# Layer-0 fields, rearrangement and opening of a cross-network kernel moved, with padded copies in DRAM

## The edit

The x0 copy for the next slot moves from step 4 to step 9 of the slot. The transposition of a block's embeddings moves ten steps ahead for blocks 2 to 15 (for block 1 only its second part moves, by one step later), and the lookups' steps move with it. The rearrangement and the copies are issued at the end of the slot before the block's last, for blocks from 2 on, and a wait for the copies is kept for each quarter. In the opening, `x_rep` and `x_rot` are loaded straight from `scratch`, the latter in seven transfers over two queues. The copies lie 42.5 KB apart in place of 40 KB. The steps of the tower move by some steps.

```diff
-XR0_AT = LAST[0] + 2
+XR0_AT = STEPS - 2
...
-X_AT = (-2 * STEPS + 7, -2 * STEPS + 9)
-TOP_AT = (5 * STEPS + 2, 5 * STEPS + 5, 5 * STEPS + 8, 6 * STEPS + 1, 6 * STEPS + 4)
+
+COPY_PAD = 640
+TOP_AT = (5 * STEPS + 2, 5 * STEPS + 5, 6 * STEPS + 3, 6 * STEPS + 6, 6 * STEPS + 9)
 SIDE_LAG = 2
-END = SLOTS * STEPS + 3 * STEPS
+END = SLOTS * STEPS + 4 * STEPS
...
+def x_steps(n):
+
+    first = 4 * STEPS * n - 2 * STEPS
+    return (first + 7, first + 10) if n == 1 else (first - 3, first)
+
...
 def lookup_steps(n):
-    begin, end = 4 * STEPS * n + X_AT[1] - 4 * STEPS + 5, 4 * STEPS * n + X_AT[0] - 3
-    begin = max(begin, 2)
+    begin, end = x_steps(n - 1)[1] + 4 if n > 1 else 2, x_steps(n)[0] - 4
     return [begin + f * (end - begin) // F0 for f in range(F0)]
...
-        copies = nc.dram_tensor("copies", (BT, DQ, 2 * COPIES, T12 * C), FP32, kind="Internal").ap()
+        copies = nc.dram_tensor("copies", (BT, DQ, 2 * COPIES, T12 * C + COPY_PAD), FP32, kind="Internal").ap()
...
+        def first_rot(queue, tiles):
+
+            queue.wait_ge(x_out, 16 * X_WRITES)
+            rows = scratch[0]
+            for t in tiles:
+                windows = bass.AP(tensor=rows.tensor, offset=rows.offset + t * D * 128,
+                                  ap=[[D * 128, F0], [T0 * D * 128, 3], [1, C]])
+                queue.dma_start(x_rot[0:3 * F0, t], windows).then_inc(rot_in, 16)
...
-            def copy_rows(n):
+            def by_block(n):
+                return scratch[n].rearrange("(r q e) s -> r q (e s)", q=DQ, e=DQ)
+
+            def order_rows(n):
                 sp.wait_ge(x_out, (n + 1) * 16 * X_WRITES)
-                rows = scratch[n].rearrange("(r q e) s -> r q (e s)", q=DQ, e=DQ)
-                sp.dma_start(rows_dram[n].rearrange("q r c -> r q c"), rows).then_inc(rows_out, 16)
-                for q in range(DQ):
-                    for a in range(2):
-                        half = rows[a * T12:(a + 1) * T12, q].unsqueeze(0).to_broadcast([COPIES, T12, C])
-                        to = copies[n, q, a * COPIES:(a + 1) * COPIES].rearrange("k (t c) -> k t c", c=C)
-                        sp.dma_start(to, half).then_inc(copies_out, 16)
+                sp.dma_start(rows_dram[n].rearrange("q r c -> r q c"), by_block(n)).then_inc(rows_out, 16)
+
+            def copy_rows(n, q):
+                for a in range(2):
+                    half = by_block(n)[a * T12:(a + 1) * T12, q].unsqueeze(0).to_broadcast([COPIES, T12, C])
+                    to = copies[n, q, a * COPIES:(a + 1) * COPIES, 0:T12 * C].rearrange("k (t c) -> k t c", c=C)
+                    sp.dma_start(to, half).then_inc(copies_out[q], 16)
...
-                if g % 4 == 0 and c == 0:
-                    sp.wait_ge(copies_out, (g // 4 + 1) * 16 * 2 * DQ)
+                if c == 0:
+                    sp.wait_ge(copies_out[g % 4], (g // 4 + 1) * 16 * 2)
...
             x_to_scratch(0)
-            copy_rows(0)
+            sp.wait_ge(x_out, 16 * X_WRITES)
             load_rep(0)
-            load_rot(0)
-            load_x(0, 0)
-            load_x(0, 1)
+            first_rot(sp, range(T0 // 2))
+            copy_rows(0, 0)
+            order_rows(0)
+            for c in range(2):
+                load_x(0, c)
+            for q in range(1, DQ):
+                copy_rows(0, q)
             for g in range(SLOTS):
+
+                if g == 3:
+                    order_rows(1)
+                    for q in range(DQ):
+                        copy_rows(1, q)
                 if g % 4 == 3:
                     load_dense(g // 4)
                 if g + 1 < SLOTS:
-                    if (g + 1) % 4 == 0:
-                        copy_rows((g + 1) // 4)
                     load_rep(g + 1)
                     load_rot(g + 1)
+                if g % 4 == 2 and 2 < g and g + 2 < SLOTS:
+                    x_to_scratch((g + 2) // 4)
                 load_x(g, 2)
                 load_x(g, 3)
                 if g + 1 < SLOTS:
...
                     load_x(g + 1, 0)
                     load_x(g + 1, 1)
                 if g % 4 == 2 and g + 2 < SLOTS:
-                    x_to_scratch((g + 2) // 4)
-                    if (g + 2) // 4 + 1 < BT:
-                        load_ids((g + 2) // 4 + 1)
+                    n = (g + 2) // 4
+                    if n == 1:
+                        x_to_scratch(1)
+                    else:
+                        order_rows(n)
+                        for q in range(DQ):
+                            copy_rows(n, q)
+                    if n + 1 < BT:
+                        load_ids(n + 1)
             sp.wait_ge(y_free, 16 * BT)
...
             x_side(0, 1, 2)
+            first_rot(act, range(T0 // 2, T0))
             copy_x0(0)
```

More of the change, by code:

```diff
@@ L99, in instance @@
     return sum(has_chunk(s) for s in range(t + 1) if s % STEPS in LAST.values()) - 1
-SIDES = sorted([(4 * STEPS * n + at, "x", n, i) for n in range(BT) for i, at in enumerate(X_AT) if n > 0]
+def x_steps(n):
+    first = 4 * STEPS * n - 2 * STEPS
+    return (first + 7, first + 10) if n == 1 else (first - 3, first)
+SIDES = sorted([(at, "x", n, i) for n in range(1, BT) for i, at in enumerate(x_steps(n))]
                + [(4 * STEPS * n + at, "top", n, i) for n in range(BT) for i, at in enumerate(TOP_AT)])
@@ L200, in build @@
         rows_out = sem("rows_out")
-        copies_out = sem("copies_out")
+        copies_out = [sem(f"copies_out{q}") for q in range(DQ)]
         rep_in = sem("rep_in")
@@ L253, in load_rep @@
                     sp.wait_ge(x0_ready, g)
[L254 to L257, removed]
+                if g == 0:
+                    rows = by_block(0)[0:F0, 0]
+                else:
+                    if g % 4 == 0 or g == 1:
+                        sp.wait_ge(rows_out, (g // 4 + 1) * 16)
+                    rows = rows_dram[g // 4, g % 4, 0:F0]
+                sp.dma_start(x_rep[0:3 * F0], rows.unsqueeze(1).to_broadcast([F0, 3, C])).then_inc(rep_in, 16)
             def load_rot(g):
-                if g > 0:
-                    sp.wait_ge(mult_s, chunks((g - 1) * STEPS + LAST[0]))
+                sp.wait_ge(mult_s, chunks((g - 1) * STEPS + LAST[0]))
                 rows = rows_dram[g // 4, g % 4]
@@ L517, in multiply @@
                     if t % STEPS == 0:
-                        dve.wait_ge(rot_in, (g + 1) * 16)
+                        dve.wait_ge(rot_in, (g + T0) * 16)
                         dve.wait_ge(x0_ready, g + 1)
```

## The program it belongs to

```python
e = stack([tbl_f[ids[:, f]] for f in range(39)], axis=1)   # (2048, 39, 16) fp32
x0 = xk = e
for idx, (W, b) in enumerate(params):                        # W: (39, 39 or 64, 128)
    z = relu(einsum('bhd,bkd,hks->bsd', x0, xk, W) + b[None, :, None])
    if idx != 2:
        xk, d = z[:, :64, :], z[:, 64:, :]
        direct.append(d)
    else:
        direct.append(z)
z = sum(concatenate(direct, axis=1), axis=-1)                # (2048, 256)
h = maximum(concatenate([z, dense_ctx], axis=1) @ W_top1 + b_top1, 0.0)
h = maximum(h @ W_top2 + b_top2, 0.0)
y = h @ W_top3
```

## Where the time went without the edit

| | before |
|---|---|
| time, median of 3 runs | 2944.17 us |
| time of the profiled execution | 2939.91 us |
| span in the profile | 2938.1 us |
| TensorE busy | 2488.2 us (85%) |
| VectorE busy | 2331.4 us (79%) |
| GpSimd busy | 2053.8 us (70%) |
| ScalarE busy | 1430.9 us (49%) |
| main DMA queue, share of 16 engines | 71.8% |
| TensorE busy in 730 to 770 us (a block boundary) | 26.46 of 40 us |
| TensorE busy in 690 to 730 us | 38.32 of 40 us |
| first multiplication of layer 0 | after a wait of 69.5 us for `x_rot` |

### Profiler output for the unedited kernel

How to read it: one execution, slowest core, us unless ns; L and a number is a source line. 1 busy time by engine, 2 the same in 40 slices (tenths; PEclk the granted TensorE clock), 3 DMA queues, 4 the chain that set the end, 5 groups by cost and what they waited for, 6 DMA issues and landing times.

```text
span 2938.1 us, 26498 instructions
## 1 busy us (share of the span) xinstructions
PE 2488.2 (85%) x8848; PEld 1652.4 (56%) x8848; DVE 2331.4 (79%) x1747; ACT 1430.9 (49%) x1689; POOL 2053.8 (70%) x1812
## 2 busy tenths in 40 slices
PE   0587979889797997979899797897979979798998
PEld 0354656556565665656566465564646656565665
DVE  1487979789787987979789697887969877797896
ACT  0254545455444554545455454554545454454554
POOL 6377859587685867859587685766858667595555
PEclk9999989999898999989999898998989989899998
DMA  3777787777776787787787688777787786877771
GB/s 101 205 181 189 182 200 182 192 186 187 184 174 185 184 187 194 183 199 182 196 194 178 172 194 187 175 172 178 182 195 180 190 185 154 201 181 195 193 172 36
DMA packets 120042, 527.94 MB, mean 180 GB/s; under 512 B 21312, under 2 KB 47056, under 8 KB 79392
## 3 DMA queue, kind: packets, MB, share of 16 engines
q1 hardware_dynamic: 99904, 521.08, 71.8%
q0 software_dynamic: 19968, 5.15, 2.1%
q10 hardware_dynamic: 32, 0.01, 0.0%
HBM read 518.29 MB, written 57.68 MB: 196 GB/s over the span
## 4 chain that ended last, share of the span: by engine, by line
PE 47%; DMA 19%; DVE 10%; POOL 9%; issue 7%; SPq 6%; ACT 2%; POOLq 0%; DVEq 0%; ACTq 0%
PE z L628 16%; PE z L644 10%; PE z L637 9%; PE z L638 9%; DMA x_rep<-rows_dram 8%; DMA xs<-copies 7%; DVE prod L533 5%; POOL low L345 5%; SPq L249 4%; DVE low L549 3%; POOL emb L332 3%; DMA scratch<-x_t 3%; DVE pp L541 2%; ACT high L466 1%; PE side L609 1%
## 5 line engine op out<-in xcount | busy, mean ns | idle before, releaser
L345 POOL TENSOR_TENSOR low<-prod,high 128x512 fp32r<-128x512 f32 x1024 | 1297.3, 1291 | 688.1 <-ACT high L466 672.9
L549 DVE TENSOR_TENSOR low<-pp,high 128x1024 fp32r<-128x1024 f32 x512 | 623.4, 1218 | 234.0 <-ACT high L470 233.6
L470 ACT ACTIVATE high<-pp 128x1024 fp32r<-128x1024 f32 x512 | 525.5, 1026 | 490.4 <-DVE pp L541 487.3
L466 ACT ACTIVATE high<-prod 128x1024 fp32r<-128x1024 f32 x512 | 542.6, 1060 | 367.6 <-DVE prod L533 349.4
L332 POOL DMA_INDIRECT emb<-in_tbl,ids_sb x624 | 595.8, 955 | 169.9 <-issue 141.2
L637 PE MATMUL z<-high,w2h 128*128 128x512 f32 x1024 | 520.8, 509 | 183.5 <-ACT high L466 183.5
L533 DVE TENSOR_TENSOR prod<-xa,y 128x1536 f32<-128x1536 f32 x256 | 447.7, 1749 | 100.6 <-PE z L628 86.9
L637 PE MATMUL z<-high,w1h 128*128 128x512 f32 x1024 | 520.7, 508 | 0.0
L533 DVE TENSOR_TENSOR prod<-xs,y 128x1536 f32<-128x1536 f32 x256 | 447.4, 1748 | 40.1 <-DMA xs<-copies 34.4
L628 PE MATMUL z<-prod,w0f 128*128 128x512 f32 x896 | 403.2, 596 | 40.4 <-DVE prod L533 40.4
L638 PE MATMUL z<-high,w2l 128*128 128x512 f32 x1024 | 418.3, 408 | 0.0
(11 more groups left out here) (44 smaller groups left out, 1911.8 us busy)
## 6 DMA issues: line engine op xcount, KB each, us to landing
xa<-copies SPq DMA_DIRECT2D x128, 1280.0 KB, 18.0
xs<-copies SPq DMA_DIRECT2D x128, 1280.0 KB, 11.0
x_rot<-rows_dram SPq DMA_DIRECT2D x64, 1638.0 KB
copies<-scratch SPq DMA_DIRECT2D x128, 320.0 KB
x_rep<-rows_dram SPq DMA_DIRECT2D x64, 234.0 KB
emb<-in_tbl,ids_sb POOLq DMA_INDIRECT x624
rows_dram<-scratch SPq DMA_DIRECT2D x16, 480.0 KB, 4.4
scratch<-x_t SPq DMA_DIRECT2D x16, 256.0 KB, 5.0
```

What stands on the lines that cost most here:

```text
L345: ins = nc.gpsimd.tensor_tensor(low[:, k % RING_L, i], prod[:, k % RING_S, nf + i], high[:, k % RING_H, i].bitcast(FP32), ALU.subtract)
L466: nc.scalar.activation(high[:, k % RING_H, 0:np_], prod[:, k % RING_S, nf:nf + np_], ACT.Copy).then_inc(high_p, 1)
L470: nc.scalar.activation(high[:, k % RING_H, np_:np_ + nd], pp[:, 0:nd], ACT.Copy).then_inc(high_d, 1)
L549: nc.vector.tensor_tensor(low[:, k % RING_L, np_:np_ + nd], pp[:, 0:nd], high[:, k % RING_H, np_:np_ + nd].bitcast(FP32), ALU.subtract).th ...
```

## Forecast, written ahead of the run

TensorE was taken to bound the kernel between block boundaries. From 2944 us, 183 (old wait) and 12 (opening) came off and 494 (new ids wait) was added: 3243 us, forecast as 3240, 8 times in 10 between 3130 and 3310.

## On the chip

Run time went up by 13.7%.

The changed kernel takes 3342.68 us (median of 4 runs, 3337.13 to 3344.53) against 2940.2 us of the kernel before in the same comparison: a ratio of 1.1367, 95% interval 1.1339 to 1.1395. It is 13.7% slower. The profiled execution has a span of 3335.3 us against 2938.1.

A forecast was written before the change was run, and what follows sets the result against it.

The forecast's parts named there:

- That the new wait outweighs the old one: At block boundaries: 494 us added by waiting for ids against 183.5 us removed; slower by over 0.3% given 0.88.
- The size of the new stall: TensorE, left only step 4's high part while GpSimd waits for ids, loses some 38 us at 13 blocks: 494 us.
- The two parts of the queue ahead of the ids: In SyncE's queue ids land after xa loads, 18.6 us, and rearrangement and copies, about 22: some 40 after step 6's multiplication.
- The whole of the old wait taken away: At 15 boundaries TensorE's idling behind ScalarE, whose x0 copy waits for x_rep, goes entirely: 183.5 us.
- The forecast's rival: Ids land ahead of queued megabytes or the queue drains faster; GpSimd waits under 15 us: about 2750 us; faster 0.10.
- The opening: The opening skips the copies too; of TensorE's first wait for VectorE, 40.4 us, 12 us are taken off.
- The sum: Whole kernel: 2944 - 183 - 12 + 494 = 3243 us.
- The padding: Wider spacing of the copies alters no count of bytes and was given nothing.

## Looking back

### Why the direction was right and the time was not

The forecast was 3240 us, between 3130 and 3310; measured were 3342.68 us. The mechanism was right, and the size of one term of the sum was off: the stall of TensorE for ids was put at 38 us a block and measured 43.7 to 45.9.

The main cause of the loss is one small transfer at the wrong place. GpSimd waits for the ids of a coming block at step 4 of a slot's 11, before its low part of that step (the remainder of the rounded products, which TensorE contracts last), and the change issues these ids behind four loads, the rearrangement and eight copies in the same queue. The wait for ids cost GpSimd 605.4 us, and TensorE stood still for 583.8 us in 13 stalls. With only the ids moved ahead of those transfers the kernel took 2894.56 us in place of 3342.68, a difference of 448 us that is more than the whole loss. With the queue's order left as it is, and GpSimd's lookups and its wait for the ids 12 steps later, it took 3027.24 us.

- **That the new wait outweighs the old one:** right. The kernel was forecast slower with a chance of 0.88, and is 13.7% slower.
- **The size of the new stall:** this term failed. It was put at 38 us for each of 13 blocks, 494 us in all; the 13 stalls of the trace add up to 583.8 us, 90 more. At one boundary TensorE stood idle for 44.53 us. The ids landed 37 us after the multiplication of step 6 ended (798.3 to 835.7 us), near the 40 that were assumed. The wrong step was that TensorE finishes its high part (the rounded products) of step 4 "about as that multiplication ends". It finished at 793.8 us, 4.5 us before, since VectorE still had both products of step 6 and a low part to do (794.17 to 798.32 us); and after the landing GpSimd needs 2.5 us for the low part before TensorE can go on. Restarted, TensorE had a granted clock of 0.50 in the first 4 us (the 1.2 GHz level; it was 1.00 before it went idle), and four matmuls took 2.08 us that had taken 1.07.
- **The two parts of the queue ahead of the ids:** the split was put at 18.6 us for the loads and 22 for the rearrangement and copies. With the ids ahead of the copies but behind the loads the kernel took 3139.78 us, so the second part is worth 15.6 us a block, and the ids landed some 22 us after the multiplication of step 6 (770.2 to 792.5 us). So the second part was put too high and the first too low, and it is by luck that their sum came near the 37 us. The Trainium skill states, in "DMA: Bandwidth & Descriptors", section "Queues, rings and completion order", that each DMA engine takes the descriptors of a ring in order, and that a completion increment lands only after that engine's earlier writes. The traces agree: ids of 19.5 KB landed 20.4 us after their issue right behind the four loads, and 5.1 us after it in the kernel before, where the last large load had been issued some 18 us earlier.
- **The whole of the old wait taken away (183.5 us):** right as a row of the trace, where TensorE no longer waits behind ScalarE for `x_rep`; as a worth of the change it was wrong, and the stall hid it. With the ids ahead, the kernel was only 49 us faster than before (2894.56 against 2943.37), not 195: TensorE's waits behind VectorE's low part were 193.4 us (28.5 of them in the opening), against 22.9 before, so most of the old wait had come back in another place. VectorE waited 233.3 us for `xs`, against 34.4 before. In the kernel before, the eight copies also went out ahead of `xs` loads, but some 23 us after the four loads ahead of them; now they go out right behind the loads, and at one boundary the next `xs` load took 24.4 us to land while the DMA engines were busy all the time. When the copies were also issued a quarter at a time in four slots, VectorE's wait fell to 51.0 us and the kernel took 2753.23 us. The forecast's rival, 2750 us if the ids cost nothing, names the time that needs both mends. Which of the two moves freed `x_rep`, the x0 copy five steps later or the copies issued earlier, no run tells apart.
- **The opening (12 us taken off):** this term failed too, by 15 us. The first layer-0 matmul started at 79.04 us in place of 96.88, but that of slot 1 at 138.57 in place of 135.64. In both kernels VectorE then stood idle until the first `xs` load had landed, and its first multiplication with `xs` started at 124.95 us in place of 122.01. The 18 us won before it were spent in that wait (25.2 us in place of 6.2). That `xs` landed no earlier since six copies lie ahead of it is likely but wasn't tested.
- **The sum:** 90 us of the stall and 15 of the opening come to 105, close to the 103 between forecast and measurement, but only because terms that the forecast didn't have come near cancelling. Between the two traces TensorE's shorter waits for GpSimd's low parts rose from 98.4 to 141.0 us, and 29 us of waits behind VectorE came after the copies of blocks 1 and 15 (16.2 and 12.8, in place of some 17 us of short ones before), where no stall for ids hid the wait for `xs`. Against that, its waits for `x_t` fell from 32.3 to 0.8 us, and its busy time from 2488.2 to 2461.3; the cause of the latter is open.
- **The padding (given nothing):** right. With the copies 40 KB apart again the kernel took 3348.95 us, 0.2% from the changed kernel.

### What to carry to other kernels

When a producer's work is moved ahead on one queue, look at each transfer that then lies behind it, small ones first, and at the step at which its reader waits; a reader that waits before unrelated work in its own order stops that work too. Work out a stall from the moment at which the starved engine has run dry to the moment at which the first missing operand is made, not from issue to landing. And bulk transfers of several uses are better issued in the portions in which they are used: here the same bytes in quarters were worth 141 us.

### What the runs showed that was not expected

The issue of a transfer can take long when much is queued. SyncE needed 7.49 us to issue eight copies in the kernel before, and 23.03 us right behind four loads of 1280 KB: 0.67 and 0.61 us for the first two, then 7.57 for the third. Issued two at a time behind the same four loads, as in the kernel of 2753.23 us, a pair took 1.3 to 1.4 us. A transfer that SyncE has next in its order, as the ids here, goes out only after that.

And a stall of one cause can hide another of about the size of the expected gain: VectorE's wait for `xs` was 63.7 us in the changed kernel and 233.3 us once the ids were mended.

Moving the copies forward also moved a wait more than it removed one. The same bytes still passed in one burst. Before, it held up `x_rep`, and TensorE stood idle for 183.5 us; moved ahead, with the ids mended, it held up `xs`, and TensorE stood idle for 193.4 us behind VectorE, 28.5 of them in the opening. Only spreading the burst over four slots brought the time down to 2753.23 us.
